# First loop of a two-layer decoder kernel: threshold decisions in the step of their counts, steps spread anew, and the layer norms' products on ScalarE

### What is the reference?

```python
x = _layernorm(x + _L0_attn_ref(x, ...))              # first loop
x = _layernorm(x + _L0_xattn_ref(x, ctx_1024, ...))   # first loop
x = _layernorm(x + _L0_ffn_ref(x, ...))               # second loop
x = _layernorm(x + _L1_attn_ref(x, ...))              # second loop
x = _layernorm(x + _L1_xattn_ref(x, ctx_1024, ...))   # cross attention of the last phase
x = _layernorm(x + _L1_ffn_ref(x, ...))               # experts

def _layernorm(x, axis=-1, eps=1e-05):
    m = jnp.mean(x, axis=axis, keepdims=True)
    v = jnp.var(x, axis=axis, keepdims=True)
    return (x - m) / jnp.sqrt(v + eps)

# _L0_attn_ref: 16 heads of 8, and a mixture over 64 "splats"
attn = softmax((x @ Wq) (x @ Wk).T * 8 ** -0.5);  std_out = attn @ (x @ Wv)
infl = jnp.exp(-0.5 * d2 / (scales * scales)) * jnp.abs(splat_importance)
gathered = einsum('bns,bnd->bsd', infl, x) / max(sum(infl, axis=1), 1e-8)
enc = relu(gathered @ We + be);  trans = einsum('bse,sef->bsf', enc, Wt) + bt
flow = einsum('bns,bsd->bnd', infl, trans @ Wd + bd) * sigmoid(x @ Wg + bg)
out = (0.6 * std_out + 0.4 * flow) @ Wo

# _L0_ffn_ref: the weights of experts 1 to 7
a = jnp.abs(w); s = jnp.sort(a.ravel()); k = max(1, int(n * 0.1 / 2))
thr_bot = s[k - 1];  thr_top = s[n - k]
tier = where(a >= thr_top, -1.0, where(a <= thr_bot, 1.0, 0.0));  w = w + 0.8 * w * tier
```

### What was edited?

Five edits. (1) `decide0/1` and `candidates0/1` go from offsets 5, 9, 1, 5 to 4, 8, 0, 4, and to the end of the list, so that the decision stands in the step of its count and the next candidates behind it in the same step. (2) `decode` keeps offset 15 and goes behind the transforms in the list; `project_x`, `qk`, `rest_qk`, `distances`, `read_distances` and `influence0` get other offsets. (3) POOL makes only two factors for each row of the layer norm, 1/sqrt(v + eps) and -mean/sqrt(v + eps), and ACT makes the product from them, in two new stages `apply0` and `apply1`, one step behind each layer norm's statistics. (4) A semaphore, and a third pair of columns in `rstd`. (5) In the cross attention of the last phase the products that nobody reads become 40 in step 0 and 8 in steps 1 to 10, from 4 in each.

```diff
-        rstd = two("rstd", [P, 2 * NT])
+        rstd = two("rstd", [P, 3 * NT])
...
+        turn_ready = Counted(sem("norm_factors_ready"))
...
         stages = [
-            (16, "flow"), (15, "decode"), (3, "max_rows0"), (8, "max_rows1"), (16, "read_flow"), (24, "mixed"), (27, "project_out"), (16, "fold_cross"), (31, "cross_out"), (22, "normalise"),
-            (5, "decide0"), (9, "decide1"), (1, "candidates0"), (5, "candidates1"),
-            (-14, "load"), (33, "store"), (-9, "qk"), (5, "gather"),
-            (-5, "distances"), (-4, "read_distances"), (-3, "influence0"), (2, "influence"),
-            (-10, "project_x"), (1, "vg"), (3, "influence_tm"), (7, "encode"),
+            (16, "flow"), (3, "max_rows0"), (8, "max_rows1"), (16, "read_flow"), (24, "mixed"), (27, "project_out"), (16, "fold_cross"), (31, "cross_out"), (22, "normalise"),
+            (-14, "load"), (33, "store"), (28, "apply0"), (32, "apply1"), (-10, "qk"), (5, "gather"),
+            (-2, "distances"), (-1, "read_distances"), (0, "influence0"), (2, "influence"),
+            (-12, "project_x"), (1, "vg"), (3, "influence_tm"), (7, "encode"),
             (4, "count0"), (8, "count1"), (8, "transform0"), (10, "transform1"), (12, "transform2"), (14, "transform3"),
-            (21, "heads_T"), (23, "mix"),
+            (15, "decode"), (21, "heads_T"), (23, "mix"),
             (-7, "splats"), (-2, "gate_bias"), (0, "magnitudes"), (11, "turn_out"),
-            (-9, "rest_qk"), (4, "turn_rows0"), (10, "turn_rows1"), (-6, "place_qk"),
+            (-10, "rest_qk"), (4, "turn_rows0"), (10, "turn_rows1"), (-6, "place_qk"),
+            (4, "decide0"), (8, "decide1"), (0, "candidates0"), (4, "candidates1"),
         ]
...
+            def apply(u, n):                                   # ScalarE
+                act.wait_ge(*turn_ready.at(2 * u + n + 1))
+                for t in range(NT):
+                    act.activation(x[u][:, t, :], r[u][:, t, :], ACT.Identity, scale=rstd[u][:, NT + t:NT + t + 1],
+                                   bias=rstd[u][:, 2 * NT + t:2 * NT + t + 1]).then_inc(x_ready.sem, 1)
...
             def normalise(u, n):                               # GpSimd
                 pool.wait_ge(*mv_ready.at(NT * (2 * u + n + 1)))
                 chain(pool.tensor_scalar(rstd[u][:, 0:NT], mv[u][:, :, 1], LN_EPS, None, ALU.add))
+                if 2 * u + n >= 3:
+                    pool.wait_ge(*x_ready.at(NT * (2 * u + n - 2)))
                 chain(pool.tensor_tensor(rstd[u][:, NT:2 * NT], rstd[u][:, 0:NT], K["eps_half"][:, 0:NT], ALU.pow))
-                for t in range(NT):
-                    pool.tensor_scalar(x[u][:, t, :], r[u][:, t, :], mv[u][:, t, 0:1], rstd[u][:, NT + t:NT + t + 1],
-                                       ALU.subtract, ALU.mult).then_inc(x_ready.sem, 1)
+                chain(pool.tensor_scalar(rstd[u][:, 2 * NT:3 * NT], mv[u][:, :, 0], -1.0, None, ALU.mult))
+                pool.tensor_tensor(rstd[u][:, 2 * NT:3 * NT], rstd[u][:, 2 * NT:3 * NT], rstd[u][:, NT:2 * NT],
+                                   ALU.mult).then_inc(turn_ready.sem, 1)
...
                 if g < LAG:                                    # cross attention of the last phase, TensorE
-                    hold_clock(pe, t_ps[:, 0, 0:2, :].rearrange("p t n -> p (t n)"), ident, 4)
+                    hold_clock(pe, t_ps[:, 0, 0:2, :].rearrange("p t n -> p (t n)"), ident, 40 if g == 0 else 8)
```

More of the change, by code:

```diff
@@ L821, in _ @@
                          influence_tm=influence_tm, gather=gather, encode=encode, decode=decode, turn_rows0=lambda u: max_rows(u, 0), turn_rows1=lambda u: max_rows(u, 1),
-                         fold_cross=fold_cross, splats=splats, turn_out=turn_out)
+                         fold_cross=fold_cross, splats=splats, turn_out=turn_out,
+                         apply0=lambda u: apply(u, 0), apply1=lambda u: apply(u, 1))
             with act.Fori(0, B // U) as it:
```

### What did one profiled run look like?

One profiled execution on the slowest core, in us unless ns is written; L12 is line 12 of the kernel. 1 busy time (PEld: TensorE's weight loads), 2 busy tenths in 40 slices (PEclk: granted clock), 3 DMA queues, 4 the chain that ended last, 5 costly groups with the idle time before them and its releaser, 6 DMA issues. The chain is left out here.

```text
span 1893.0 us, 43515 instructions
## 1 busy us (share of the span) xinstructions
PE 1659.8 (88%) x15508; PEld 1274.4 (67%) x15508; DVE 1327.3 (70%) x4587; ACT 1140.6 (60%) x2772; POOL 1043.6 (55%) x1598
## 2 busy tenths in 40 slices
PE   7989898888989999999999999999868999499930
PEld 4566566656777777777777777776646777389920
DVE  5687778773767788888888888997745885601127
ACT  2565566542788877778887787876413776144412
POOL 4566667673245565656666665667431442175275
PEclk8898899999989999999999999999977999689965
DMA  4111111100200000000000000000012330345322
GB/s 99 49 48 55 53 36 55 51 26 26 78 1 2 1 2 7 9 7 8 7 8 7 1 8 7 6 4 6 7 57 76 108 95 16 102 73 78 58 63 85
DMA packets 80222, 70.22 MB, mean 37 GB/s; under 512 B 16001, under 2 KB 67083, under 8 KB 79883
## 3 DMA queue, kind: packets, MB, share of 16 engines
q1 hardware_dynamic: 74730, 56.33, 9.8%
q0 software_dynamic: 4608, 9.45, 3.5%
q10 hardware_dynamic: 672, 1.67, 0.2%
HBM read 26.52 MB, written 13.63 MB: 21 GB/s over the span
## 5 line engine op out<-in xcount | busy, mean ns | idle before, releaser
L2293 POOL TENSOR_SCALAR probs<-probs,rsums 128x128 f32<-128x128 f32 (+1 forms) x512 | 208.7, 426 | 295.2 <-DVE rsums L2190 294.5
L1056 POOL TENSOR_SCALAR at_least<-magnitudes,candidates 128x512 bf16<-128x512 f32 x128 | 198.1, 1563 | 145.0 <-DVE candidates L941 145.0
L1911 ACT ACTIVATE probs<-probs,low 128x130 f32<-128x130 f32 (+1 forms) x512 | 227.7, 460 | 5.6 <-DVE low L2174 5.4
L2174 DVE CUSTOM_DVE_ANT_0 probs<-dist,pq,nmin 128x128 f32<-128x128 f32 (+1 forms) x512 | 181.3, 409 | 67.7 <-PE pq L1627 67.6
L1013 DVE TENSOR_REDUCE negmax<-ps_scores 128x4 f32<-128x1024 f32 x128 | 156.1, 1220 | 55.6 <-PE ps_scores L632 53.6
L810 ACT ACTIVATE pT<-ps_scoresT 128x1024 f32<-128x1024 f32 x128 | 131.1, 1024 | 66.6 <-PE ps_scoresT L640 61.2
L2184 DVE COPY pT<-pq 128x384 f32<-128x384 f32 x256 | 130.1, 549 | 3.9 <-PE pq L1642 3.9
L1822 ACT ACTIVATE qn<-pq 128x512 f32<-128x512 f32 x128 | 77.3, 604 | 72.5 <-PE pq L1484 71.0
L3315 POOL DMA_INDIRECT m_x<-token_rows,m_idx_put x80 | 75.7, 947 | 80.2 <-DVE m_idx_put L3245 33.2
L1627 PE MATMUL pq<-k1T,q1T 64*128 64x128 f32 (+1 forms) x1024 | 119.1, 351 | 0.1
L3267 DVE COPY m_y<-pm 128x256 f32<-128x256 f32 x40 | 17.0, 425 | 140.1 <-PE pm L3153 140.1
(11 more groups left out here) (546 smaller groups left out, 5122.6 us busy)
## 6 DMA issues: line engine op xcount, KB each, us to landing
qkT<-qk_parts SPq DMA_DIRECT2D x48, 256.0 KB, 2.6
cqT<-cq_parts SPq DMA_DIRECT2D x24, 256.0 KB, 2.5
expert_answers<-m_y SPq DMA_DIRECT2D x40, 128.0 KB, 2.1
m_w<-in_L_ffn_moe_w_dram SPq DMA_DIRECT2D x16, 256.0 KB, 5.6
ckT<-ck_parts SPq DMA_DIRECT2D x24, 128.0 KB, 2.7
x<-in_x_dram SPq DMA_DIRECT2D x16, 128.0 KB, 2.2
qkT<-no_max_rows SPq DMA_DIRECT2D x16, 128.0 KB, 2.4
x_mid<-x SPq DMA_DIRECT2D x16, 128.0 KB, 1.8
```

Of the source, the lines that this page charges most:

```text
L1056: pool.tensor_scalar(at_least[:, a, :], mags[:, 512 * (a // 2):512 * (a // 2) + 512], cf[:, a:a + 1], None, ALU.is_ge).then_inc(mask_ready ...
L1911: ins = act.activation(probs[:, a, keys_nulls(i, w)], probs[:, a, keys_nulls(i, w)], ACT.Exp, bias=low[:, a, i:i + 1], scale=-1.0, accum_o ...
L2174: ins = dve.tensor_tensor_reduce(probs[:, a + t, keys(i, w)], dist[:, (1 - t) * P:N], ps[:, t * P:t * P + w], slopes[h], nmin[u][:, t, h:h ...
L2293: ins = pool.tensor_scalar(probs[:, a + t, keys(i, w)], probs[:, a + t, keys(i, w)], rsums[:, a + t, i:i + 1], 1.0, ALU.mult, ALU.mult)
```

### How fast was the old version?

| | |
|---|---|
| time, median of 3 runs | 1894.66 us (1884.83 to 1894.76) |
| profiled execution, its own time | 1894.8 us |
| its span | 1893.0 us |
| busy over the span: PE, DVE, ACT, POOL | 88%, 70%, 60%, 55% |
| first loop: row maxima of the scores, first and last start | 19.8 and 420.6 us |
| last store of the first loop issued | 466.3 us |
| busy in 200 to 300 us: PE, DVE, ACT, POOL | 89.6, 79.5, 59.4, 69.8 us |
| granted PE clock in 25 to 50, 75 to 100, 200 to 300 us | 0.66, 0.80, 0.97 |
| last phase, granted PE clock in 1420 to 1430, 1440 to 1460, 1460 to 1480 us | 0.50, 0.63, 1.00 |

### What was expected?

The prediction took the order of TensorE's work to bound the first loop. It summed 16 us from two waits and 2 us at the loop's end to 18 us off, giving 1877 us, range 1860 to 1894.

### Faster or slower?

Slower: a run takes 2.5% more time than it did.

The kernel after the change took 1935.03 us in the median of 10 executions (1931.18 to 1949.02), the kernel before 1890.83 us (1884.83 to 1897.57). The ratio is 1.0247, 95% interval 1.0219 to 1.0276: slower by some 44 us. The profiled execution after took 1937.19 us, with a span of 1935.3 us.

A forecast was written before the change was run, and what follows sets the result against it.

The forecast's parts named there:

- The two waits: First loop: TensorE's waits for masks before a count and the last transform before the decode, about 14 and 8 us; 16 counted.
- held back 6 us of the 22: First loop: only 16 of 22 us counted, as VectorE stands in the count's step and gains meet VectorE's maxima or ACT's exponentials.
- The other moved offsets: First loop: the prediction's sum had no term for the moved distances and project_x.
- ACT has room for the products: First loop's steady part: ACT, busy 59%, takes the layer norms' products, some 1 us more an item; nothing won.
- ACT's wait for the factors: First loop, slow side: ACT waiting ahead of its exponential could cost TensorE as much as the masks did.
- VectorE standing in the count's step: First loop, slow side: VectorE waiting there until TensorE has counted could cost TensorE as much as the masks did.
- A wait costs its own length: First loop: what TensorE waits for is mostly lost time; 16 us counted from 22 us of waits.
- 40 idle products: Last phase's cross attention: about 10 us, some 5 us beyond the keys' wait; a better clock gives that back; net 0.
- Two us at the loop's end: End of the first loop, two layer norms in series: moving their products off GpSimd gives about 2 us.
- slow case: VectorE's and ACT's new waits each cost as much as the masks did, 40 products cost 5 us: 1905 us.

### Why was the prediction wrong?

The prediction was 1877 us, faster than the 1891 us of before; the kernel took 1935 us. It said that two waits of TensorE in the first loop would go, one for GpSimd's masks before a count and one for VectorE's last transform before the decode, and that they were worth 16 us. Point by point:

- **The two waits go: right.** Between 100 and 400 us they fell from 10.4 and 6.1 us to 0.0 and 0.1 us. With all moved offsets put back and the rest of the change kept, both are 0.0 us and the first loop took 388.3 us against 400.8 before: 12.5 us of the 16 forecast. The forecast had held back 6 us of the 22 that the two waits came to, in part because the gain would meet VectorE's row maxima; that was right in kind, as TensorE's waits for them rose there from 5.4 to 16.6 us.
- **The other moved offsets cost nothing: wrong, and this is the step that failed.** The sum had no term for them; it looked at what the moved decisions and the moved decode wait for, and not at the PSUM banks that the moved `distances` and `project_x` hold. The main cause of the measured time is the move of the distances and their reading three steps later, into TensorE's step 6 and VectorE's step 7. There VectorE reads the bank only behind the second layer norm's statistics, and TensorE, which in its step 7 opens four banks from a ring of four, and five in every other item, gets this one for the mix or the values and stands up to 2.2 us for it, 20.5 us in all between 50 and 410 us. With these three offsets alone put back the kernel took 1875.8 us, 59 us less; with the move alone made in the kernel before, 1957.6 us against 1894.6, though there the waits for the distances' bank were only 6.7 us and the one for the masks doubled to 22.6 us, and how the move works in that kernel is not shown. With only VectorE's reading moved to the front of its step, and every bank used as in the change, it took 1893.6 us, 41 us less; that is the late reading, shown by itself.
- **ACT has room for the products, at 1 us an item: wrong in size and in place.** One took 482 ns and the two of a norm 0.88 us together, so 1.8 us an item. The Trainium skill, "ScalarE: Activation LUTs", section "What ACT_TABLE_LOAD costs", gives an activation 186 ns + 0.833 ns a column, and about 93 ns more for each operand that points to a value per row; with two such operands and 128 columns that is an estimate of about 480 ns, and the trace agrees with its 482. What cost was not the load but the place: in step 4 of an item ACT waited for GpSimd's factors (1.40 us in one case) and made the products before it read the turned (transposed) x out of its bank, and TensorE waited for that bank, 10.3 us in all between 50 and 410 us. The prediction had named ACT's wait for the factors as a way to the slow side, through its exponentials; it worked through a bank. With the products back on GpSimd, and all else as in the change, the kernel took 1915.5 us, 19.5 us less. With the distances at their old place that wait shrank to 3.2 us by itself, so the two causes don't add.
- **VectorE standing in the count's step: not a visible cost.** It was the other way named to the slow side. With the decisions at their new place and the offsets back, the kernel is faster than before, at 1868.3 us.
- **A wait costs its own length: wrong.** The prediction turned us of waits into us of time, one to one. With the wait for the distances' bank filled by 16 products that nobody reads, and the bank free no earlier, the kernel took 1915.5 us, 19.5 us less than the change; not all of that need be the clock's, as the waits for the turned x fell from 10.3 to 3.9 us as well. Behind nine of ten such waits, of about 2 us each, the granted clock was 0.50, the lower of the two levels (1.2 GHz), for 3 to 27 us: 16 products of the values took 1.94 us and not 1.07. The mean granted clock between 100 and 400 us was 0.95 before, 0.82 with the change, 0.97 with the distances back. An estimate from these means and the idle times puts some 39 of the 54 us that TensorE lost in this stretch down to the clock, and 10 us to longer waits. The Trainium skill, "TensorE: Matmul & The Clock Gate", section "A second HAM failure mode: psum-queue depth-cycling", tells of a kernel that cycles through PSUM banks, stands idle for moments between groups of products and swings between the two clocks; the traces here agree, with 0.82 against 0.95.
- **40 idle products would take 10 us, 5 us longer than the wait they fill, and the clock would give it back: wrong in size, on the good side.** They were priced with four products behind the wait of before, 1.03 us at the half clock. The wait begins at the full clock: four products just ahead of it had taken 0.60 us in the kernel before, and the 40 took 4.55 us. The keys' landing was still waited for, 0.62 us, the clock was 1.00 in the steps behind and not 0.62, and that phase took 152.7 us instead of 161.5. The sum had 0 for it. In all six kernels profiled with the 40 products it took 152.7 to 154.7 us, in the two without them 161.5 and 165.8 us.
- **Two us at the loop's end: right.** From the first loop's last row maximum to its last store it took 43.5 us, 45.7 before, and 45.5 with the products back on GpSimd.

The sum would have been near without the missing term, in part by luck: the change with the distances left where they were took 1875.8 us, 12.8 us below the 1888.6 us of the kernel before beside it, where 18 were forecast. In its profile the first loop gave 11.3 us of the 16, and the last phase gave 8.8 us that the sum had put at 0.

The prediction's slow case, 1905 us, had VectorE's and ACT's new waits cost as much as the masks did, 14 us each, and the idle products 5 us. Added to 1877 us that is 1910 us, or 1904 us if the 6 us already held back count towards it. The measured time lay above either, and the moved banks stood in neither.

### What carries over to other kernels?

When a stage is moved in a software pipeline, ask of each buffer that it fills who reads it, what stands ahead of that reading in the reader's order, and who needs the buffer next; a product that needs none of the data waits all the same. Put the reading of a shared bank at the front of the reader's step, and keep a stage that waits for another engine from standing ahead of one. In a loop like this one, price a wait of TensorE at its length and at the stretch at the lower clock that can follow it, and where a wait can't be avoided, fill it with products that nobody reads: where the clock was still up, 40 of them took 4.55 us.

### What was not expected of the hardware?

- What follows an idle time of TensorE of about 1.9 us is not the same each time. Behind one that ended at 271.9 us the granted clock was 0.50 for 3 us; behind one of 1.86 us that ended at 301.4 us it was 0.50 from 302.3 to 329.0 us, although TensorE was busy all that time; behind one of 1.79 us that ended at 183.8 us it stayed at 1.00 until 192 us. A gap of 0.34 us with 16 idle products ahead of it, in the same place, was followed by products at full speed.
- When VectorE's reading of the distances was moved ahead of five small instructions of together 1.3 us, the first loop took 48.6 us less, while the waits for that bank fell by only 10.7 us (in 360 us of it).
